# A two-layer adjacency kernel: the first row pair's halves interleaved, x centred on ScalarE, the last norms rearranged

## The chip, the cores and the metric

One core of a Trainium2 chip (trn2). The metric is the device time of one execution in microseconds. It does not include the host.

## The reference

`x` and `h` are 8192 x 128, `adj` is 8192 x 8192 with positive entries, all float32.

```python
x = layernorm(x + 0.9 * (adj @ x) + 0.1 * h)
fc = x @ W + b
d = sum(adj, axis=1)
dinv = 1 / (sqrt(d) + 1e-8)
out = layernorm(x + (adj * dinv[:, None] * dinv[None, :]) @ fc)
```

The second product can only begin on columns whose rows have been through the first norm, and it uses the same `adj` again.

## The kernel before, in words

**Tiling.** `adj` is cut into blocks of 512 rows by 1024 columns (2 MB). The rows come in 16 halves, two for each of 8 row pairs; the columns in 8 chunks, and chunk c of x is loaded once (512 KB). A step is one block; it is two batches of 512 columns (`PER_CHUNK` = 2), so 200 steps are 400 batches. For a batch VectorE turns the block with 32x32 transposes (`turn`, L384, and L389 into PSUM on even batches), ScalarE rounds three of its four slices to the fp32r type (`heighten`, L529, L533), GpSimd subtracts to get the remainders (`lower`, L672; `low_of_psum`, L372, on VectorE), and TensorE multiplies: one slice in full fp32 (L820), then three slices as high and low parts (L829, L841). `low` lies over `turned`; four slots exist (`SLOTS`), so VectorE can be up to four batches ahead of TensorE.

**x.** Each chunk is centred first: VectorE sums each row (L361), adds minus the mean (L363) and sets the last column to one (L367), so that this column of the product gives the row sum d. ScalarE copies and rounds (L516, L517), GpSimd takes the remainder (L663).

**Order of the work.** `plan` writes out the list of steps. A FIRST visit multiplies one half of rows with x; as soon as a chunk c below its own has its y (the scaled dense output), its block serves x and y at once (`known`, two targets). MID visits add second-layer blocks that were not known yet and store the partial sum in DRAM; LAST visits do the rest of the second layer, add the stored part with an identity matmul (L804) and end in the output. The 64 last batches are LAST visits, all with one target.

**Stages.** All engines walk the same list of batches. After batch n they call `beside(n)`, which does the stages that are due: `due(kind, n, stage)` names the visit whose end plus `stage` is n; its rank is its place among the visits of its kind, by their ends. For FIRST visits, ending at e: copy of the sums at e+2 (`EVACUATE`, L540) and four transposes on TensorE (L850), row sum and residual at +4, +5, moments at +6 (L409, L413), scales on VectorE (L418, L420, L422) and `normalise` on ScalarE (L566) at +7, transposes back (L868) at +7, dense layer (L874) at +9, the part for the second layer at +10, bias and y at +11 and +12, store of the part at +12, load of the next h at +14. For LAST visits: copy and transposes (L595, L862) at +2 into `nat` or `side` in turn, moments at +3, `last_deviation` on ScalarE (L607) also at +3, scales (L473, L475) and `last_normalise` (L615) at +4, the store from GpSimd's queue (L722) at +6. `meanvar`, `rstd` and `shift` are small SBUF tiles; one `meanvar` serves all.

**PSUM.** Five accumulator banks `acc`, one bank each for `turned_ps`, `nat` and `side`. FIRST visits use banks 0 and 1 by turns (their y part 2 and 3), MID visits bank 4, LAST visits the bank that has been free longest (`bank_before`, `bank_free`).

**Loads.** `adj_in` has three slots (`RING`). SP's queue loads two of the four partition groups of a block (L326), ScalarE's queue the other two, three steps ahead. All of x but half of chunk 0 is loaded from SP's queue (L331). Residual, h, parts and outputs go through GpSimd's queue.

Of the kernel before, what the change touches and what calls it, by code (L numbers as in the profile page):

```python
# [41 lines left out]
STORE_PART = 12  # L42
LOAD_H = 14

# [7 lines left out]
LAST_STATS = 3  # L52
LAST_SCALES = 4
LAST_STORE = 6
# [18 lines left out]
def plan(chunks):  # L73
# [4 lines left out]
    for i in range(chunks):  # L78
# [26 lines left out]
    for r, half in ((2, 0), (1, 0), (2, 1), (1, 1), (3, 0), (3, 1), (chunks - 1, 0), (chunks - 1, 1)):  # L105
        steps += last(r, half)
# [3 lines left out]
def bass_adj_resnorm(nc, x, adj, h, w, b, out):  # L110
# [24 lines left out]

    def due(kind, n, stage):

        return [rank[v] for v in ended[kind] if end_batch[v] + stage == n]
# [5 lines left out]
                        if m == 0 or before > firsts_before[m - 1]}  # L144

# [14 lines left out]
    def bank(v):  # L160
        return rank[v] % 2 if visits[v][0] == FIRST else MID_BANK if visits[v][0] == MID else last_bank[v]
# [13 lines left out]
    with ExitStack() as ctx:  # L175
# [37 lines left out]
        x_sum = sb("x_sum", [P, 2, SLICES])  # L213
        acc_sb = sb("acc_sb", [P, TILES, P])
# [11 lines left out]
        meanvar = sb("meanvar", [P, TILES, 2])  # L226
# [12 lines left out]
        part = h_in[:, :, :].rearrange("p t f -> p (t f)")  # L239
        mid_part = normed[:, :, :].rearrange("p t f -> p (t f)")  # L240

# [25 lines left out]
        x_centred = sem("x_centred")  # L267
# [50 lines left out]
        out_stored = [sem(f"out_stored{t}") for t in range(2)]  # L318

# [16 lines left out]
        def _(sp):  # L336
            load_x(sp, (0, 1), 0)
# [4 lines left out]
            load_adj(sp, (0, 1), 1)  # L342
            load_x(sp, range(QUADS), 2)
            load_adj(sp, (0, 1), 2)
            load_x(sp, range(QUADS), 3)
            for n in range(TOTAL):
                if n % PER_CHUNK == PER_CHUNK - 1:
                    q = n // PER_CHUNK + RING
                    if q < LOADS:
                        sp.wait_ge(turned_ready, n + 1)  # L350
                        load_adj(sp, (0, 1), q)
                    if q + 1 < CHUNKS:
                        load_x(sp, range(QUADS), q + 1)
            for t in range(2):
                sp.wait_ge(out_stored[t], LOAD * (BLOCKS // 2))

        @block.vector
        def _(dve):
            def centre(c):
# [6 lines left out]
                dve.wait_ge(x_shifted, c + 1)  # L366
                nc.vector.memset(x_raw[:, c, :, F - 1], 1.0).then_inc(x_centred, 1)  # L367
# [39 lines left out]
            def moments(of, bn_done, done, k):  # L407
# [4 lines left out]
                for t in range(TILES):  # L412
                    last = nc.vector.bn_aggr(meanvar[:, t, :], bn[:, t, :])  # L413
# [11 lines left out]
            def sum_part(e):  # L425
# [3 lines left out]
                into = part.rearrange("f (a s r) -> f a s r", a=QUADS, s=TILES)  # L429
                if first_known[ended[FIRST][e]] is None:  # L430
                    nc.vector.tensor_copy(into, turned_x1).then_inc(part_summed, 1)
# [31 lines left out]
            def last_moments(f):  # L463
                dve.wait_ge(last_turned, f + 1)
                if f > 0:
                    dve.wait_ge(last_std_ready, f)
                moments(last_nat[f % 2], last_bn_ready, last_stats_ready, f)

            def last_scales(f):
# [5 lines left out]
                nc.vector.scalar_tensor_tensor(shift[:, :], meanvar[:, :, 0], -1.0, rstd[:, :],  # L475
                                               ALU.mult, ALU.mult).then_inc(last_shift_ready, 1)

            def beside(n):
                for e in due(FIRST, n, RESIDUAL):
                    add_residual(e)  # L480
                for e in due(FIRST, n, STATS):
                    dve.wait_ge(pre_ready, e + 1)
                    moments(nat, bn_ready, stats_ready, e)
# [16 lines left out]
            centre(0)  # L500
            centre(1)
# [416 lines left out]
```

## Time and profile before

| | |
|---|---|
| runs | 1688.75, 1689.64, 1693.49 us; median 1689.64 |
| the profiled execution | 1687.45 us, its span 1685.7 us |
| busy, share of the span | PE 94%, POOL 78%, DVE 73%, ACT 44% |
| chain that ended last | PE 81%, DVE 8%, DMA 6% |
| moved | 450.09 MB, mean 267 GB/s |

The span is the time from the first to the last instruction in the trace. PE is TensorE (its weight loads are shown apart), DVE VectorE, ACT ScalarE, POOL GpSimd. The page also cuts the span into 40 slices of 42 us and gives each engine's busy tenths: PE starts with 2, 6, 8, 8, stays at 9 until the last four slices and ends with 8, 8, 9, 5.

### The profile page before, as it was taken

The page shows a single profiled execution, that of the slowest core. Times are in us where ns is not written, and L with a number is a line of the kernel's source. Part 1 is how long each engine was busy: PE and PEld are TensorE (multiplying, and loading weights), DVE is VectorE, ACT ScalarE, POOL GpSimd, SP SyncE. Part 2 cuts the span into 40 slices and gives each one's busy share as a digit, 9 for nine tenths or more (in the row PEclk, how much of TensorE's full clock was granted, in tenths as well). Part 3 has the DMA queues.
Part 4 walks back from the last instruction along what each step waited for, and adds up shares of the span by engine and source line. Part 5 has one row for each costly group of instructions (what it writes and reads, how often), then busy time and mean ns, then how long its engine had stood idle before and what let it go on. Part 6 is the DMA issues. An engine that isn't in the chain of part 4 may idle for free.

```text
span 1685.7 us, 17286 instructions
## 1 busy us (share of the span) xinstructions
PE 1591.4 (94%) x5984; PEld 1109.1 (66%) x5984; DVE 1228.4 (73%) x1361; ACT 741.0 (44%) x1098; POOL 1315.8 (78%) x664
## 2 busy tenths in 40 slices
PE   2688999999999999999999999999999999998895
PEld 1455667776777777777777777777767777665563
DVE  4978888878676666656585767767766767988885
ACT  2345555444444443434353444434334434555554
POOL 3788999888777677666687878777877777898886
PEclk9799999999999999999999999999999999998987
DMA  9999999999999999999999999999999999999991
GB/s 239 226 274 317 301 316 326 300 283 291 266 260 263 248 247 245 224 235 227 223 275 268 291 259 314 270 288 243 284 259 248 279 276 265 323 338 278 287 280 45
DMA packets 441462, 450.09 MB, mean 267 GB/s; under 512 B 17184, under 2 KB 435232, under 8 KB 441376
## 3 DMA queue, kind: packets, MB, share of 16 engines
q1 hardware_dynamic: 219648, 213.81, 51.5%
q10 hardware_dynamic: 211744, 210.00, 49.4%
q0 software_dynamic: 9984, 25.18, 5.2%
q8 instruction: 48, 0.79, 0.2%
q14 instruction: 38, 0.31, 0.1%
HBM read 438.44 MB, written 10.49 MB: 266 GB/s over the span
## 4 chain that ended last, share of the span: by engine, by line
PE 81%; DVE 8%; DMA 6%; issue 2%; POOL 1%; SPq 1%; ACT 1%; ACTq 0%; POOLq 0%; DVEq 0%
PE acc L829 37%; PE acc L820 23%; PE acc L841 18%; DMA adj_in<-in_adj_dram 5%; DVE turned L384 4%; DVE x_raw L363 1%; POOL low L672 1%; PE acc L804 1%; SPq L331 1%; PE nat L874 1%; DMA x_raw<-in_x_dram 1%; DVE turned_ps L389 1%; DVE bn L409 0%; PE side L868 0%; ACT high L529 0%
## 5 line engine op out<-in xcount | busy, mean ns | idle before, releaser
L672 POOL TENSOR_TENSOR low<-turned,high 128x1024 fp32r<-128x1024 f32 (+1 forms) x400 | 1171.8, 2947 | 315.1 <-ACT high L529 313.6
L384 DVE STREAM_TRANSPOSE turned<-adj_in 128x1536 f32<-128x1536 f32 (+1 forms) x400 | 814.1, 2035 | 348.6 <-PE acc L841 300.7
L529 ACT CAST high<-turned 128x1024 fp32r<-128x1024 f32 (+1 forms) x400 | 505.8, 1264 | 810.1 <-PE acc L829 490.1
L829 PE MATMUL acc<-high,x_split 128*128 128x512 f32 x1728 | 606.9, 466 | 3.9 <-ACT high L529 3.8
L829 PEld LDWEIGHTS acc<-high,x_split 128*128 128x128 f32 x1728 | 332.7, 194 | 209.4 <-issue 113.5
L829 PE MATMUL acc<-high,y_split 128*128 128x512 f32 x1344 | 429.2, 427 | 0.0
L820 PE MATMUL acc<-turned,x_full 128*128 128x512 f32 x576 | 304.7, 611 | 67.1 <-DVE turned L384 66.9
L829 PEld LDWEIGHTS acc<-high,y_split 128*128 128x128 f32 x1344 | 252.7, 188 | 103.3 <-issue 48.8
L841 PE MATMUL acc<-low,x_split 128*128 128x512 f32 x864 | 282.8, 394 | 3.7 <-POOL low L672 3.7
L820 PE MATMUL acc<-turned,y_full 128*128 128x512 f32 x448 | 229.5, 594 | 0.0
L841 PE MATMUL acc<-low,y_split 128*128 128x512 f32 x672 | 226.6, 391 | 0.1
L841 PEld LDWEIGHTS acc<-low,x_split 128*128 128x128 f32 x864 | 163.6, 190 | 41.5 <-POOL low L672 5.0
L820 PEld LDWEIGHTS acc<-turned,x_full 128*128 128x128 f32 x576 | 105.4, 192 | 94.1 <-issue 71.0
L841 PEld LDWEIGHTS acc<-low,y_split 128*128 128x128 f32 x672 | 125.9, 188 | 29.0 <-POOL low L672 1.3
L389 DVE STREAM_TRANSPOSE turned_ps<-adj_in 128x512 f32<-128x512 f32 x200 | 136.7, 684 | 0.0
L372 DVE TENSOR_TENSOR low<-turned_ps,high 128x512 fp32r<-128x512 f32 x200 | 130.3, 652 | 0.1
L820 PEld LDWEIGHTS acc<-turned,y_full 128*128 128x128 f32 x448 | 83.2, 189 | 61.6 <-issue 53.8
L533 ACT CAST high<-turned_ps 128x512 fp32r<-128x512 f32 x200 | 115.6, 578 | 0.0
L663 POOL TENSOR_TENSOR x_split<-x_raw,x_split 128x384 fp32r<-128x384 f32 x16 | 15.7, 1000 | 36.5 <-ACT x_split L517 36.5
L678 POOL DMA_DIRECT2D h_in<-in_L_gnn_h_dram x64 | 34.9, 552 | 5.5 <-issue 2.8
L722 POOL DMA_DIRECT2D out_dram<-normed x64 | 34.8, 550 | 2.9 <-ACT normed L615 2.9
L678 POOL DMA_DIRECT2D resid<-in_x_dram x64 | 34.9, 552 | 0.0
(66 smaller groups left out, 510.0 us busy)
## 6 DMA issues: line engine op xcount, KB each, us to landing
adj_in<-in_adj_dram SPq DMA_DIRECT2D x400, 512.0 KB, 9.0
adj_in<-in_adj_dram ACTq DMA_DIRECT2D x400, 512.0 KB, 11.4
resid<-in_x_dram POOLq DMA_DIRECT2D x64, 64.0 KB, 6.9
h_in<-in_L_gnn_h_dram POOLq DMA_DIRECT2D x64, 64.0 KB, 6.7
part_scratch<-h_in POOLq DMA_DIRECT2D x16, 256.0 KB, 6.9
part_in<-part_scratch POOLq DMA_DIRECT2D x16, 256.0 KB, 6.9
out_dram<-normed POOLq DMA_DIRECT2D x64, 64.0 KB, 5.9
x_raw<-in_x_dram SPq DMA_DIRECT2D x30, 128.0 KB, 11.5
```

Source lines behind the costliest of these rows:

```text
L331: eng.dma_start(x_raw[a * QUAD:(a + 1) * QUAD, c, :, :], x_v[c, a]).then_inc(x_loaded[c], 16)
L372: nc.vector.tensor_tensor(low[t][:, SPLITS, :], turned_ps[:, :], high[:, n % HIGHS, SPLITS - 1, :].bitcast(F32), ALU.subtract).then_inc(lo ...
L384: nc.vector.transpose(turned[t][:, 0:m, :].rearrange("p s (g r) -> p s g r", r=QUAD), view[:, k * BATCH:k * BATCH + m, :, :]).then_inc(tur ...
L389: nc.vector.transpose(turned_ps[:, :].rearrange("p (g r) -> p g r", r=QUAD), view[:, k * BATCH + m, :, :]).then_inc(turned_ps_ready, 1)
L529: nc.scalar.copy(high[:, n % HIGHS, parts, :], turned[t][:, 1:1 + parts.stop, :]).then_inc(high_ready, 1)
L533: nc.scalar.copy(high[:, n % HIGHS, SPLITS - 1, :], turned_ps[:, :]).then_inc(high_ps_ready, 1)
L672: nc.gpsimd.tensor_tensor(low[t][:, 1:1 + parts.stop, :], turned[t][:, 1:1 + parts.stop, :], high[:, n % HIGHS, parts, :].bitcast(F32), AL ...
L678: pool.dma_start(tile[a * QUAD:(a + 1) * QUAD, :, :], source[i, half, a]).then_inc(loaded, 16)
L722: pool.dma_start(outt_v[i, half, a], last_normed[f % 2][a * QUAD:(a + 1) * QUAD, :, :]).then_inc(out_stored[f % 2], 16)
L820: nc.tensor.matmul(to, full[:, k, :], turned[t][:, 0, :], start=begins_here, stop=False)
L829: last = nc.tensor.matmul(to, split[:, k * SPLITS + s, u, :], high[:, n % HIGHS, s, :], start=False, stop=False)
L841: last = nc.tensor.matmul(to, split[:, k * SPLITS + s, 0, :], low[t][:, 1 + s, :], start=False, stop=ends and s == SPLITS - 1)
```

## The change

Four things, by the diff:

- Row pair 0 is done in one pass: its two halves take turns, chunk by chunk, so a chunk of x is needed every second step. In row pair 1 the steps on chunks without y come first and the known ones later. Norms of FIRST visits are kept at least 8 batches apart (`SPACING`, `begin_last`).
- x: VectorE only sums and sets the ones; ScalarE scales the sums to a shift and adds it with eight activations of 128 x 127 per chunk. Each queue loads half of every chunk; the work on chunk c stands after batch 4c-3. At the start the first block comes ahead of chunk 1.
- FIRST norms: the moments lie in PSUM (`side`). Until the first MID visit the part is built in `normed` and no longer in `h_in`, so the next h is loaded earlier; the part is stored at +11.
- LAST norms: moments at +5 in the visit's own accumulator bank, scales and `last_normalise` at +6, store at +7. A bank is given to the next visit when the shift is ready. The order of the last visits is (2,0), (2,1), (1,0), (3,0), (3,1), (7,0), (7,1), (1,1) instead of (2,0), (1,0), (2,1), (1,1), (3,0), (3,1), (7,0), (7,1), where (1, x) takes four batches and the others two. The last four outputs are stored from SP's queue.

```diff
-STORE_PART = 12
+STORE_PART = 11
+SPACING = 8
-LAST_STATS = 3
-LAST_SCALES = 4
-LAST_STORE = 6
+LAST_STATS = 5
+LAST_SCALES = 6
+LAST_STORE = 7
+BY_SP = 12
@@ plan
-    for i in range(chunks):
+    visits += [(FIRST, i, half) for i in range(2) for half in range(2)]
+    steps += [(half, c, False) for c in range(chunks) for half in range(2)]
+    light = list(range(1, chunks))
+    steps += [(2, c, False) for c in light] + [(3, c, False) for c in light[:3]] + [(2, 0, True)]
+    steps += [(3, c, False) for c in light[3:]] + [(3, 0, True)]
+    for i in range(2, chunks):
...
-    for r, half in ((2, 0), (1, 0), (2, 1), (1, 1), (3, 0), (3, 1), (chunks - 1, 0), (chunks - 1, 1)):
+    for r, half in ((2, 0), (2, 1), (1, 0), (3, 0), (3, 1), (chunks - 1, 0), (chunks - 1, 1), (1, 1)):
@@ stages, banks
+    begin_last = dict(enumerate(end_batch))
+    for u, v in zip(ended[FIRST], ended[FIRST][1:]):
+        begin_last[v] = max(end_batch[v], begin_last[u] + SPACING)
     def due(kind, n, stage):
-        return [rank[v] for v in ended[kind] if end_batch[v] + stage == n]
+        return [rank[v] for v in ended[kind] if begin_last[v] + stage == n]
+    FIRST_IN_H = min(behind for behind in mid_behind_first.values())
     def bank(v):
-        return rank[v] % 2 if visits[v][0] == FIRST else MID_BANK if visits[v][0] == MID else last_bank[v]
+        if visits[v][0] == FIRST:
+            return MID_BANK if rank[v] == 2 else rank[v] % 2
+        return MID_BANK if visits[v][0] == MID else last_bank[v]
+    def new_x(n):
+        c = n // (2 * PER_CHUNK) + 1
+        return c if n % (2 * PER_CHUNK) == 1 and c < CHUNKS else None
+        def part_of(e):
+            return mid_part if e < FIRST_IN_H else h_in[:, :, :].rearrange("p t f -> p (t f)")
+        meanvar = moments_in(side)
+        def last_meanvar(f):
+            return moments_in(acc[bank(ended[LAST][f])])
@@ SP's queue
+            load_x(sp, (0, 1), 1)
+            load_adj(sp, (0, 1), 1)
+            load_adj(sp, (0, 1), 2)
...
-            load_x(sp, range(QUADS), 1)
...
-                    if q + 1 < CHUNKS:
-                        load_x(sp, range(QUADS), q + 1)
+                if new_x(n) and new_x(n) + 1 < CHUNKS:
+                    load_x(sp, (0, 1), new_x(n) + 1)
+            for f in range(BY_SP, BLOCKS):
+                store_out(f)
@@ VectorE
-                nc.vector.scalar_tensor_tensor(x_raw[:, c, :, :],
-                                               x_sum[:, c % 2, :].unsqueeze(2).to_broadcast((P, SLICES, F)), -1.0 / F,
-                                               x_raw[:, c, :, :], ALU.mult, ALU.add).then_inc(x_shifted, 1)
...
-                moments(last_nat[f % 2], last_bn_ready, last_stats_ready, f)
+                moments(last_nat[f % 2], last_meanvar(f), last_bn_ready, last_stats_ready, f)
@@ ScalarE, prepare(c)
+                act.wait_ge(x_summed, c + 1)
+                nc.scalar.activation(x_shift[:, c % 2, :], x_sum[:, c % 2, :], ACT.Copy,
+                                     scale=-1.0 / F).then_inc(x_shift_ready, 1)
+                act.wait_ge(x_shift_ready, c + 1)
+                for s in range(SLICES):
+                    last = nc.scalar.activation(x_raw[:, c, s, 0:F - 1], x_raw[:, c, s, 0:F - 1], ACT.Identity,
+                                                bias=x_shift[:, c % 2, s:s + 1])
...
             load_x(act, (2, 3), 0)
-            for q in range(RING):
-                load_adj(act, (2, 3), q)
+            load_adj(act, (2, 3), 0)
+            load_x(act, (2, 3), 1)
+            load_adj(act, (2, 3), 1)
             act.wait_ge(eps_ready, 1)
             act.wait_ge(row_ready, 1)
             prepare(0)
-            prepare(1)
+            load_adj(act, (2, 3), 2)
...
+                if new_x(n):
+                    prepare(new_x(n))
+                    if new_x(n) + 1 < CHUNKS:
+                        load_x(act, (2, 3), new_x(n) + 1)
@@ ScalarE, normalise(e) and last_normalise(f)
+                elif e > 0:
+                    act.wait_ge(part_stored, 16 * e)
...
-                if f >= 2:
+                if 2 <= f < BY_SP + 2:
                     act.wait_ge(out_stored[f % 2], LOAD * (f // 2))
+                elif f >= BY_SP + 2:
+                    act.wait_ge(out_stored_sp[f % 2], LOAD * ((f - BY_SP) // 2))
@@ GpSimd, load_h(e)
-                if e > 0:
+                if e > FIRST_IN_H:
                     pool.wait_ge(part_stored, 16 * e)
+                elif e > 0:
+                    pool.wait_ge(pre_ready, e)
@@ TensorE, bank_free(n)
-                        pe.wait_ge({FIRST: acc_copied, MID: mid_summed, LAST: last_copied, PART: part_summed}[reader],
+                        pe.wait_ge({FIRST: acc_copied, MID: mid_summed, LAST: last_shift_ready, PART: part_summed}[reader],
```

## Rows read from the trace of the kernel before

**Rows 1.** Windows: PE, PEld, DVE, ACT, POOL busy us, PE clock, DMA share, GB/s

```profile
26.00:98.00 72.00, 50.38 (x134) 31.77 (x135) 67.28 (x45) 26.43 (x33) 54.08 (x35) 0.81 1.14 220
200.00:300.00 100.00, 98.90 (x383) 69.09 (x383) 85.68 (x102) 52.02 (x81) 92.33 (x44) 1.00 1.10 321
1490.00:1667.00 177.00, 158.11 (x546) 102.32 (x545) 151.16 (x220) 99.90 (x186) 152.97 (x104) 0.92 0.89 257
```

**Rows 2.** Timeline: start us, us, engine, line; VectorE at 24 to 42, ScalarE at 0 to 26

```profile
24.19 1.77 DVE L384 STREAM_TRANSPOSE turned<-adj_in 128x1536 f32<-128x1536 f32 x1
...
41.21 8.31 DVE L363 SCALAR_TENSOR_TENSOR x_raw<-x_sum,x_raw 128x1024 f32<-128x1024 f32 x1
...
1.70 9.54 ACTq L326 DMA_DIRECT2D adj_in<-in_adj_dram  x6
...
12.64 0.40 ACT L516 COPY x_full<-x_raw 128x256 f32<-128x256 f32 x1
```

**Rows 3.** Groups (page, by form): busy us, mean ns of one, idle before, releaser

```profile
L363 DVE SCALAR_TENSOR_TENSOR x_raw<-x_sum,x_raw 128x1024 f32<-128x1024 f32 x8 | 28.8, 3597 | 0.3
...
L475 DVE SCALAR_TENSOR_TENSOR shift<-meanvar,rstd 128x4 f32<-128x4 f32 x16 | 32.1, 2005 | 0.5
...
L372 DVE TENSOR_TENSOR low<-turned_ps,high 128x512 fp32r<-128x512 f32 x200 | 130.3, 652 | 0.1
...
L672 POOL TENSOR_TENSOR low<-turned,high 128x1536 fp32r<-128x1536 f32 x200 | 700.2, 3501 | 248.6 <-ACT high L529 247.8
...
L672 POOL TENSOR_TENSOR low<-turned,high 128x1024 fp32r<-128x1024 f32 x200 | 478.6, 2393 | 66.5 <-ACT high L529 65.8
...
L549 ACT ACTIVATE side<-nat 128x127 f32<-128x127 f32 x64 | 15.4, 288 | 0.5
...
L529 ACT CAST high<-turned 128x1024 fp32r<-128x1024 f32 (+1 forms) x400 | 505.8, 1264 | 810.1 <-PE acc L829 490.1
...
L533 ACT CAST high<-turned_ps 128x512 fp32r<-128x512 f32 x200 | 115.6, 578 | 0.0
...
L517 ACT CAST x_split<-x_raw 128x768 fp32r<-128x768 f32 x8 | 6.6, 827 | 0.0
...
L663 POOL TENSOR_TENSOR x_split<-x_raw,x_split 128x384 fp32r<-128x384 f32 x16 | 15.7, 1000 | 36.5 <-ACT x_split L517 36.5
...
L722 POOL DMA_DIRECT2D out_dram<-normed x64 | 34.8, 550 | 2.9 <-ACT normed L615 2.9
```

**Rows 4.** DMA: SP's queue q1 at 30 to 40, all at 60 to 80, 110 to 130, 1460 to 1500

```profile
q1 hardware_dynamic: 2537, 1.96, 111.0%
...
DMA packets 5401, 4.60 MB, mean 230 GB/s; under 512 B 200, under 2 KB 5400, under 8 KB 5400
...
DMA packets 6403, 6.37 MB, mean 319 GB/s; under 512 B 197, under 2 KB 6402, under 8 KB 6402
...
DMA packets 13466, 13.58 MB, mean 340 GB/s; under 512 B 427, under 2 KB 13400, under 8 KB 13464
```

**Rows 5.** Timeline of VectorE: the turns of batches 30 and 64

```profile
155.33 1.78 DVE L384 STREAM_TRANSPOSE turned<-adj_in 128x1536 f32<-128x1536 f32 x1 [0.21 <-DMA adj_in<-in_adj_dram]
...
273.64 1.78 DVE L384 STREAM_TRANSPOSE turned<-adj_in 128x1536 f32<-128x1536 f32 x1 [1.79 <-DMA adj_in<-in_adj_dram]
```

**Rows 6.** Waits, 1490 to 1667: total us, times, longest us

```profile
POOL low L672 <- ACT high L529: 23.8, 9, 3.9
...
DVE bn L409 <- PE side L862: 20.8, 7, 4.3
```

**Rows 7.** Timeline of VectorE in the last norms

```profile
1568.08 4.40 DVE L475 SCALAR_TENSOR_TENSOR shift<-meanvar,rstd 128x4 f32<-128x4 f32 x1
```

**Rows 8.** Groups: the dense layer on TensorE

```profile
L874 PE MATMUL nat<-w_sb,acc_sb 128*128 128x128 f32 x128 | 16.9, 275 | 0.0
```

**Rows 9.** Timeline of VectorE after the last batch

```profile
1667.99 0.89 DVE L409 BATCH_NORM_STATS2 bn<-nat 128x6 f32<-128x128 f32 x4 [1.47 <-PE nat L862]
...
1671.39 0.89 DVE L409 BATCH_NORM_STATS2 bn<-side 128x6 f32<-128x128 f32 x4 [0.81 <-PE side L862]
```

More of the change, by code:

```diff
@@ L318, in bass_adj_resnorm @@
         out_stored = [sem(f"out_stored{t}") for t in range(2)]
+        out_stored_sp = [sem(f"out_stored_sp{t}") for t in range(2)]
         def load_adj(eng, quads, q):
@@ L336, in _, with store_out @@
         def _(sp):
+            def store_out(f):
+                _, i, half = visits[ended[LAST][f]]
+                sp.wait_ge(last_normed_ready, f + 1)
+                for a in range(QUADS):
+                    sp.dma_start(outt_v[i, half, a],
+                                 last_normed[f % 2][a * QUAD:(a + 1) * QUAD, :, :]).then_inc(out_stored_sp[f % 2], 16)
             load_x(sp, (0, 1), 0)
             load_adj(sp, (0, 1), 0)
+            load_x(sp, (0, 1), 1)
+            load_adj(sp, (0, 1), 1)
+            load_adj(sp, (0, 1), 2)
             sp.dma_start(w_sb[:, :], w).then_inc(const_loaded, 16)
             sp.dma_start(b_sb[:, :], b.rearrange("(a n) -> a n", a=1).to_broadcast((P, F))).then_inc(const_loaded, 16)
-            load_x(sp, range(QUADS), 1)
[L342 to L345, printed above, removed]
             for n in range(TOTAL):
@@ L412, in moments @@
                 for t in range(TILES):
-                    last = nc.vector.bn_aggr(meanvar[:, t, :], bn[:, t, :])
+                    last = nc.vector.bn_aggr(to[:, t, :], bn[:, t, :])
                 last.then_inc(done, 1)
@@ L428, in sum_part @@
                 turned_x1 = acc_sb[:, :, :].rearrange("f s (a r) -> f a s r", a=QUADS)
-                into = part.rearrange("f (a s r) -> f a s r", a=QUADS, s=TILES)
+                into = part_of(e).rearrange("f (a s r) -> f a s r", a=QUADS, s=TILES)
                 if first_known[ended[FIRST][e]] is None:
-                    nc.vector.tensor_copy(into, turned_x1).then_inc(part_summed, 1)
+                    nc.vector.tensor_copy(into, side[:, :].rearrange("f (s a r) -> f a s r", a=QUADS,
+                                                                     s=TILES)).then_inc(part_summed, 1)
                 else:
@@ L474, in last_scales @@
                 dve.wait_ge(last_rstd_ready, f + 1)
-                nc.vector.scalar_tensor_tensor(shift[:, :], meanvar[:, :, 0], -1.0, rstd[:, :],
+                nc.vector.scalar_tensor_tensor(shift[:, :], last_meanvar(f)[:, :, 0], -1.0, rstd[:, :],
                                                ALU.mult, ALU.mult).then_inc(last_shift_ready, 1)
@@ L540, in copy_sums @@
                 nc.scalar.activation(acc_sb[:, :, :].rearrange("f s (a r) -> f s a r", a=QUADS),
-                                     acc[e % 2][:, :].rearrange("f (a s r) -> f s a r", a=QUADS, s=TILES),
+                                     acc[bank(ended[FIRST][e])][:, :].rearrange("f (a s r) -> f s a r", a=QUADS, s=TILES),
                                      ACT.Copy, scale=by_row[:, 0:1]).then_inc(acc_copied, 1)
@@ L606, in last_deviation @@
                     d = place(ended[LAST][f]) * TILES + t
-                    last = nc.scalar.activation(std[:, t:t + 1], meanvar[:, t, 1:2], ACT.Sqrt, bias=eps_all[:, d:d + 1])
+                    last = nc.scalar.activation(std[:, t:t + 1], last_meanvar(f)[:, t, 1:2], ACT.Sqrt, bias=eps_all[:, d:d + 1])
                 last.then_inc(last_std_ready, 1)
@@ L691, in store_part @@
                 pool.wait_ge(part_summed, e + 1)
-                pool.dma_start(part_d[place(ended[FIRST][e])], part).then_inc(part_stored, 16)
+                pool.dma_start(part_d[place(ended[FIRST][e])], part_of(e)).then_inc(part_stored, 16)
             def load_mid(m):
@@ L789, in bank_free @@
                 if n == first_batch[v]:
-                    if kind == FIRST and rank[v] > 1:
+                    if kind == FIRST and rank[v] > 2:
                         pe.wait_ge(acc_copied, rank[v] - 1)
@@ L809, in highs @@
                 t = n % SLOTS
-                if v == 0 and k == 0:
+                if visits[v] == (FIRST, 0, 0) and k == 0:
                     pe.wait_ge(x_full_ready, c + 1)
```

52 lines of the change are left out of this document (26 added, 26 removed).

## The prediction

> **What bounds the kernel now.** I read the page first, then the windows, the timelines of both ends, and the groups by form. The profiled execution took 1687.45 us; its span is 1685.7, 1.75 less. The median of the runs is 1689.64, 2.19 above that execution: I make the sum against 1687.45 and add the 2.19 at the end.
>
> The page's slices show TensorE full for almost the whole middle and thin at both ends; the windows say how thin [rows 1]. From 26 to 98 us PE runs 134 matmuls in 72 us, while 200 to 300 holds 383. From 1490 to 1667 it runs 546 in 177; at the middle's rate (98.90 us for 383) those take 141. A batch with one target has 11 matmuls, so 2.84 us at that rate and 5.7 a step of two batches. The middle is bound by PE's own work, which the change leaves alone: time can come only from the two ends.
>
> **The start.** The first turn of an adjacency block begins at 24.19 [rows 2], because VectorE first centres chunk 1. Then each step of row pair 0 brings a new chunk of x. VectorE's centring (L363) takes 8.31 us beside GpSimd's subtraction [rows 2] and 28.8 in all for eight [rows 3]; VectorE is busy 67.28 of 72 us [rows 1]. All x behind chunk 0 goes through SP's queue: from 30 to 40 us that queue (q1) carries 2537 packets [rows 4]. Both queues together move 5401 packets in 20 us at 60 to 80, but 6403 at 110 to 130, where no x is loaded [rows 4]. So adjacency step 15 (batch 30) is turned at 155.33 and step 32 at 273.64, 6.96 us a step between them [rows 5].
>
> **The end.** Here the final norms sit among batches of one target each; from batch 359 to the last there are 41. GpSimd works 152.97 of the 177 us [rows 1] and waits 23.8 for ScalarE's high copies; VectorE waits 20.8 for the transposes of a finished tile in `side` [rows 6], since the statistics stand only 3 batches behind a visit's end and PE is not there yet. The other cause: L475, four elements wide, takes 4.40 us at 1568.08, while GpSimd subtracts [rows 7], and 32.1 in all for sixteen [rows 3].
>
> **The change, part by part.**
> *Start.* Until batch 31 the queues must bring 16 adjacency steps of 2048 packets (2 MB in 1 KB rows) and 8 chunks of 1024 (512 KB in 512-byte rows): 40,960, with residual, h and constants about 41,500. That is as before. What changes is who paces it: a chunk is needed every second step, each queue carries half of x, and chunk 1 no longer stands ahead of the first turn. At 320 packets per us (6403 in 20) a pair of steps, 5120 packets, is 16.0 us. The other engines per pair, by [rows 3]: GpSimd 2 x (2.39 + 3.50) + 2 x 1.00 = 13.8; ScalarE 4 x 1.26 + 2 x 0.58 = 6.2 for the highs, 1.2 for the copy [rows 2] and cast of x, plus the centring. ScalarE's activation over 128x127 with SBUF as its source is not in the trace. Nearest is L549, 288 ns each from PSUM; eight would be 2.3 us. I take 3.0, since a small instruction's start is not fully in its busy time, and 4 as the bad end. With the shift and the semaphores ScalarE needs 10.8 of 16. GpSimd waits about 1.5 us per pair behind sum, shift and centring: 15.3, still inside 16.0. VectorE loses L363 for good and keeps the sum. So step 15 lands at 2 + 41,500/320 = 132, 23 us sooner. From this goes block 0's norm on PE: it lay under the transfers of row pair 0 and now lies in row pair 1, which PE fills. Its dense part is 16.9/16 = 1.06 us [rows 8], its two sets of four transposes together about as much: 2.1, with GpSimd's issues beside it 3. **Term: -20.** Ends: 0 (at 270 packets per us, as at 60 to 80, step 15 lands at 156) and -31 (at 337, as at 1460 to 1500 [rows 4], and nothing lost to the norm).
> *ScalarE's queue.* It now issues 2 x loads per chunk. Its six adjacency issues at 1.70 took 9.54 us [rows 2], so an issue into a full queue blocks the high copies behind it, by up to 4 us a pair. It blocks just when transfers are the limit; uncovered, it adds to the slower rival. The third ring slot's load goes behind `prepare(0)`, so the first copy of x starts near 8 us instead of 12.64 and PE near 16: inside the term.
> *Middle.* The part buffer in `normed`, the earlier h loads and the store one batch sooner change only the order on GpSimd's queue; its issues stay as many, and PE's lead of up to four batches covers it: 0. Without cover, a load of four issues costs 2.2 us [rows 3]. The spacing of 8 batches keeps norms 0 and 1 apart. The new wait of normalise on the part store asks for a transfer issued 4 batches, some 12 us, before: 0.
> *End.* Statistics at +5 come when PE has passed the transposes: VectorE's 20.8 us of waits go. With `meanvar` in PSUM L475 has one SBUF input. The nearest form with one input in PSUM is L372, whose 200 have a mean of 652 ns [rows 3]; it shows no such stretching, so I take 0.2 us for L475, with today's mean of 2.0 as the bad end. VectorE falls from 151 us busy to about 122. Late next is GpSimd: 21 x 3.50 + 20 x 2.39 = 121, 12 stores at 4 x 0.55 and 12 part loads at 0.55 make 154, before and after alike, since ranks 0 to 11 still store from there. PE needs 141; the transfers (20 steps of 2.1 MB, 6.3 MB of parts and outputs) about 142 at 340 GB/s [rows 4]. With three within 15 us of the bound I give GpSimd back two thirds of its 23.8 us. **Term: -16**, ends 0 and -22. Inside it are new waits: a bank is freed by the shift instead of the copy, and for the visit of (6,1) that is the batch in which it starts (0.5 us of PE); and where visits end two batches apart, PE's transposes of rank f stand in the batch of ScalarE's normalise of rank f-2, four times about 0.5 us.
> VectorE's access to PSUM is dearer by the Trainium skill (Perfetto Trace Analysis, "Optimizing Scalar/DVE Operations"): about 125 ns of overhead against 60 on SBUF. By that, four aggregations and one shift cost 0.3 us more per norm, an estimate of 5 us over 16; were VectorE the bound, the term would be -11. No aggregation into PSUM is in the trace of before, so none of its rows bears this out or not.
> *Tail.* Now ranks 14 and 15 both run behind the last main matmul: statistics at 1667.99 and again at 1671.39 [rows 9]. After the change rank 14 has ended four batches earlier and one chain is left: 3.4 us less at best. SP's issues I price as POOL's. **Term: -2.5**, ends 0 and -4.
>
> Sum: 1687.45 - 38.5 = 1648.95; with 2.19, **1651 us**.
>
> **The rivals.**
> *x costs by its packets, on whichever queue.* 270 packets per us holds while x is loaded; SP's queue alone did 254 [rows 4], and splitting it wins nothing. Start 0, rest -18.5: 1671. For it: the rate rises just when x ends. Against: VectorE, not the queues, was full then. The Trainium skill says so too (DMA: Bandwidth & Descriptors, "Issuing engines are not separate DMA queues"): transfers started on several engines interleave on the same 16, and only issue time is saved; the 254 of one queue beside the 270 of two agree with that rule, the 320 later do not speak of x at all. Chance 0.15.
> *The end only moves its stall.* The transposes behind the normalise of rank f-2, and GpSimd's stores in bursts, keep 13 of the 16 us: 1664. Chance 0.12.
> *Row pair 1 gives back.* It now runs ten light steps in a row, and where a step takes 6.96 us of transfers and norms PE's 5.7 cannot be used: 10 us back, 1661. Chance 0.08.
> *Slower: x in the way of the ring.* VectorE and ScalarE both stand still for x in mid-step, so ring slots come free late and the transfers idle meanwhile. Each pair is then 16.0 plus the chain of sum 1.2, shift and centring 3.2, copies 1.2 and GpSimd's 2.0, 23.6 us; eight pairs from 12 us on end at 201, where step 16 now starts at 155.3 + 7 = 162: +39 - 18.5, 1710. It decides from 21.1 us a pair, where 12 + 8P passes 162 + 18.5. Against: three slots deep, the queues hold about 19 us of transfers when a chunk is waited for. Chance 0.05.
> Start and end both failing (1687): 0.03. The forecast has 0.57.
>
> **How the numbers follow.** About 0.3%, 5 us, can be told from no change. All cases but the last two are faster: 0.92; same 0.03; slower 0.05. The range runs from the good ends (-31, -20, -3: 1636) to just past the packet rival, 1675.
>
> **What would show it.** Right: first matmul near 16 us; batch 30 turned near 132; L363 gone and its eight activations at 0.3 to 0.4 us; batch 64 turned near 253; no wait of the statistics on transposes; the shift at 0.2 us; GpSimd's idle behind 1465 or so under 10 us; the last main matmul 16 us above what the start gave. Wrong: a pair of steps above 18 us, x or ring waits while the queues idle, or final batches still at 4.3 us each.

## The result and the profile after

| | before | changed |
|---|---|---|
| median of four runs | 1690.97 us | 1636.53 us |
| lowest and highest | 1688.75, 1693.49 | 1631.05, 1639.10 |
| profiled execution, its span | 1687.45, 1685.7 | 1638.88, 1637.1 |

The ratio is 0.9665, with a 95% interval from 0.9645 to 0.9685. Forecast were 1651 us and a range down to 1636: the direction and the places were right, the size was too small. The median of 1636.53 lies at the lower edge of that range; by the ratio the time is 1634 us beside the 1690.97 of before, below the edge.

The page's busy line and two rows of its slices, changed kernel:

```profile
PE 1570.5 (96%) x5984; PEld 1100.0 (67%) x5984; DVE 1174.5 (72%) x1353; ACT 756.0 (46%) x1170; POOL 1308.1 (80%) x648
...
PE   2989899999999999999999999999999999999997
...
POOL 5999989888787777767587779687776787799997
```

PE now starts with 2, 9, 8, 9, 8 and stays at 9 up to the last slice but one; GpSimd is at 9 in four of the last five. The windows of the changed kernel, with the same columns as [rows 1]:

```profile
26.00:98.00 72.00, 63.67 (x218) 43.09 (x219) 51.63 (x45) 43.03 (x73) 64.00 (x35) 0.98 1.12 308
...
200.00:300.00 100.00, 98.64 (x384) 68.92 (x383) 83.30 (x103) 51.15 (x84) 89.96 (x46) 1.00 1.10 308
...
1472.00:1627.00 155.00, 146.30 (x552) 96.81 (x551) 125.67 (x230) 97.04 (x192) 152.74 (x102) 1.00 0.99 297
```

218 matmuls where [rows 1] had 134, VectorE down from 67 to 52 us busy; the middle is the same; at the end 552 matmuls take 155 us instead of 546 in 177, and GpSimd works 152.74 of the 155. The clock granted to TensorE, the column behind POOL's, is 0.98 and 1.00 at the two ends, where it was 0.81 and 0.92. There TensorE had waited more; no run separates what the clock gives from what the shorter waits give.

For where the time went I take the starts of VectorE's turns as milestones. These are differences of start times in the two traces, in us:

| stretch | before | changed | difference | forecast |
|---|---|---|---|---|
| start to the turn of batch 32 | 162.5 | 136.3 | -26.2 | -23 |
| batches 32 to 64 (row pair 1) | 111.1 | 118.3 | +7.2 | +3 |
| 64 to 336 (the middle) | 1131.8 | 1133.1 | +1.3 | 0 |
| 336 to 358 | 79.1 | 78.6 | -0.5 | 0 |
| 358 to the end of the last lower | 182.0 | 160.3 | -21.7 | -16 |
| from there to the end of the span | 19.2 | 10.5 | -8.7 | -2.5 |
| sum | 1685.7 | 1637.1 | -48.6 | -38.5 |

The turns of batches 30 and 64, which answer to [rows 5], and the first matmul, in the timeline of the changed kernel:

```profile
128.73 1.78 DVE L427 STREAM_TRANSPOSE turned<-adj_in 128x1536 f32<-128x1536 f32 x1 [0.75 <-DMA adj_in<-in_adj_dram]
...
254.61 1.78 DVE L427 STREAM_TRANSPOSE turned<-adj_in 128x1536 f32<-128x1536 f32 x1 [2.27 <-DMA adj_in<-in_adj_dram]
...
29.11 2.05 PE L880 MATMUL acc<-turned,x_full 128*128 128x512 f32 x2 [29.11 <-DMA b_sb<-in_L_gnn_b_dram]
```

TensorE starts at 29.1 and not near 16, which was not foreseen: it waits once for W and b before its first matmul, and their loads now stand behind the third block on SP's queue, in the kernel before behind the first. And row pair 1 gives 7 us back, where the sum had 3. Its waits, changed kernel, 128 to 260 us:

```profile
DVE turned L427 <- DMA adj_in<-in_adj_dram: 18.1, 8, 4.8
...
PE nat L910 <- DVE y_split L497: 3.8, 1, 3.8
```

Groups of the changed kernel that answer to [rows 3]: the centring on ScalarE, the aggregation into `side` and into an accumulator bank, the last shift, and the stores left on GpSimd.

```profile
L559 ACT ACTIVATE x_raw<-x_raw,x_shift 128x127 f32<-128x127 f32 x64 | 19.6, 388 | 0.3
...
L456 DVE BATCH_NORM_AGGREGATE side<-bn 128x2 f32<-128x6 f32 x64 | 6.2, 166 | 0.5
...
L456 DVE BATCH_NORM_AGGREGATE acc<-bn 128x2 f32<-128x6 f32 x64 | 6.2, 165 | 0.6
...
L517 DVE SCALAR_TENSOR_TENSOR shift<-acc,rstd 128x4 f32<-128x4 f32 x16 | 2.6, 162 | 0.6
...
L780 POOL DMA_DIRECT2D out_dram<-normed x48 | 26.2, 553 | 0.0
```

Waits from 1466 to 1622 us; [rows 6] had 23.8 for the same wait of GpSimd:

```profile
POOL low L728 <- ACT high L579: 1.5, 3, 0.8
```

### The profile page after: what moved, and what is told of

Its sections match the earlier page's. It is cut to its first block, busy times and chain, and to the rows that moved or that the text cites. A ratio compares the mean times of both kernels' runs of the same rounds, so it can differ in the third digit from the quotient of the medians.

```text
span 1637.1 us, 17354 instructions
## 1 busy us (share of the span) xinstructions
PE 1570.5 (96%) x5984; PEld 1100.0 (67%) x5984; DVE 1174.5 (72%) x1353; ACT 756.0 (46%) x1170; POOL 1308.1 (80%) x648
## 4 chain that ended last, share of the span: by engine, by line
PE 74%; POOL 9%; DMA 9%; DVE 4%; ACT 2%; issue 1%; SPq 1%; POOLq 0%; ACTq 0%; DVEq 0%
PE acc L889 34%; PE acc L880 21%; PE acc L901 17%; POOL low L728 7%; DMA adj_in<-in_adj_dram 5%; DMA x_raw<-in_x_dram 3%; DVE turned L427 2%; POOL out_dram L780 2%; ACT x_raw L559 1%; PE nat L934 1%; DMA b_sb<-in_L_gnn_b_dram 1%; SPq L365 1%; ACT high L579 0%; DVE x_sum L408 0%; PE nat L910 0%
## 5 line engine op out<-in xcount | busy, mean ns | idle before, releaser
L889 PE MATMUL acc<-high,x_split 128*128 128x512 f32 x1728 | 598.7, 461 | 9.8 <-ACT high L579 9.8
L889 PEld LDWEIGHTS acc<-high,x_split 128*128 128x128 f32 x1728 | 326.5, 190 | 205.4 <-issue 116.9
L880 PE MATMUL acc<-turned,x_full 128*128 128x512 f32 x576 | 297.0, 597 | 31.9 <-DMA b_sb<-in_L_gnn_b_dram 29.1
L889 PEld LDWEIGHTS acc<-high,y_split 128*128 128x128 f32 x1344 | 253.0, 188 | 103.4 <-issue 48.6
L415 DVE TENSOR_TENSOR low<-turned_ps,high 128x512 fp32r<-128x512 f32 x200 | 131.1, 656 | 23.9 <-ACT high L583 23.8
L880 PEld LDWEIGHTS acc<-turned,x_full 128*128 128x128 f32 x576 | 105.2, 190 | 54.7 <-issue 29.1
L486 DVE SCALAR_TENSOR_TENSOR nat<-nat,dinv_all,b_sb 128x128 f32<-128x128 f32 x64 | 18.1, 351 | 25.1 <-PE nat L934 25.1
```

The costliest lines, as they stand in the source:

```text
L415: nc.vector.tensor_tensor(low[t][:, SPLITS, :], turned_ps[:, :], high[:, n % HIGHS, SPLITS - 1, :].bitcast(F32), ALU.subtract).then_inc(lo ...
L486: last = nc.vector.scalar_tensor_tensor(nat[:, t, :], nat[:, t, :], dinv_all[:, d:d + 1], b_sb[:, :], ALU.mult, ALU.add)
L880: nc.tensor.matmul(to, full[:, k, :], turned[t][:, 0, :], start=begins_here, stop=False)
L889: last = nc.tensor.matmul(to, split[:, k * SPLITS + s, u, :], high[:, n % HIGHS, s, :], start=False, stop=False)
```

## The experiments

Ratios are to the kernel before, in runs on the same chip. Spans differ by several us between executions of the same code. The stage times below are from one trace each; in six traces with the same code up to there (the changed kernel twice and the four runs that alter only its end), batches 32 to 64 took from 110.7 to 120.5 us, so I read nothing under 5 us from that stretch. Batch 30 was turned at 125.3 to 131.6 in these six, and batch 64 at 243.5 to 257.7. The last stretch is steady: 159.4 to 160.3 in all kernels that leave it alone.

### The tail: who stores the last outputs

```diff
-BY_SP = 12
+BY_SP = 16
```

> The changed kernel with all outputs stored from GpSimd's queue again. From the last lower's end to the end of the span the trace of before shows 19.2 us and the changed one 10.5. Theory Q (GpSimd's queue itself costs at the end: before, the last bytes land at 1679.7 and the span ends at 1685.7): the stretch goes back to about 17, with some 6 us of nothing behind the last byte, total +6 to +7 us over the changed kernel. Rival C (what was won is the overlap of rank 14's norm with the last lower, whoever stores): the stretch stays within 1.5 us of 10.5, total +0 to +1.5.

```diff
+BY_SP = 12        # in the kernel before: ranks 12 to 15 from SP's queue
...
```

> The kernel before with only the last four outputs stored from SP's queue. Theory Q: 5.5 to 8 us less than before (about 1684), no gap behind the last byte. Rival C: at most 2 us less, since ranks 14 and 15 still run one behind the other.

| | last lower to end of span | last byte to end of span | ratio | interval |
|---|---|---|---|---|
| before | 19.2 us | 6.7 us | | |
| before, last four by SP | 12.6 | 0.7 | 0.9964 | 0.9947 to 0.9981 |
| changed | 10.5 | 0.9 | 0.9665 | 0.9645 to 0.9685 |
| changed, all by GpSimd | 17.7 | 6.8 | 0.9713 | 0.9681 to 0.9745 |

The queue is worth 6.6 us in the one and 7.2 in the other; the overlap of rank 14, what is left between 19.2 and 17.7 or 12.6 and 10.5, is 1.5 to 2.1. Theory Q holds, and the column on the last byte shows where: the pause behind the last byte follows the queue in both kernels. The trace of the changed kernel with all stores by GpSimd shows where the time lies. First its last store in the timeline, then the GB/s of 1620 to 1690 us in 40 slices of 1.75 us:

```profile
1633.19 2.17 POOL L779 DMA_DIRECT2D out_dram<-normed  x4 [0.39 <-ACT normed L668]
...
GB/s 37 0 0 61 127 112 37 112 112 38 0 0 0 0 0 0 0 0 0 0 0 0 0 0 0 0 0 0 0 0 0 0 0 0 0 0 0 0 0 0
```

The last bytes fall in the tenth slice, before 1637.5 (a finer window puts them before 1636.25), and the span ends at 1643.0, 10.1 us after the last activation. In the changed kernel the last norm's activations begin at 1631.98, end at 1633.5, and the span ends 3.6 us later:

```profile
1631.98 1.51 ACT L669 ACTIVATE normed<-side,shift,rstd 128x128 f32<-128x128 f32 x4 [0.44 <-DVE shift L517]
```

What the program waits for in those 6 to 7 us behind the last byte is not in the trace; that it follows from the last stores being GpSimd's is shown by the two swaps, one in each direction.

### The last norms: moments, stages, order

```diff
         def last_meanvar(f):
-            return moments_in(acc[bank(ended[LAST][f])])
+            return mv_sb                     # [P, TILES, 2] in SBUF
...
+                if f > 0:                    # VectorE, last_moments(f)
+                    dve.wait_ge(last_std_ready, f)
```

> The changed kernel with the last norms' moments in SBUF, stages as changed (5, 6, 7). Theory S (the stages did it; GpSimd is the bound and VectorE has slack): the shift takes 1 to 4.5 us beside GpSimd again, but the 41 last batches grow by no more than 3 us, total +0 to +3. Rival P (the shift's stretching is what held the last batches): +8 to +14 us.

```diff
-LAST_STATS, LAST_SCALES, LAST_STORE = 5, 6, 7
+LAST_STATS, LAST_SCALES, LAST_STORE = 3, 4, 6
```

> The changed kernel with moments in PSUM but the old stages (3, 4, store at 6). Theory S: statistics wait 2 to 4 us for the transposes again, GpSimd idles, total +12 to +20. Rival P: the shift is short, so the last batches stay near their new pace, total +0 to +6.

The third run makes both edits and restores the old order of the last visits (and the wait that the SBUF moments need):

```diff
-    for r, half in ((2, 0), (2, 1), (1, 0), (3, 0), (3, 1), (chunks - 1, 0), (chunks - 1, 1), (1, 1)):
+    for r, half in ((2, 0), (1, 0), (2, 1), (1, 1), (3, 0), (3, 1), (chunks - 1, 0), (chunks - 1, 1)):
```

> The changed kernel with the last norms as before in three ways at once: moments in SBUF, stages 3, 4, 6, and the old order of the last visits; the start and the four outputs from SP stay changed. From the turn of batch 358 to the end of the last lower the kernel before took 182.0 us, the changed one 160.3, moments alone undone 167.2, stages alone undone 163.2. If the two causes added up, undoing both gives 170. Theory M (each of them alone is mostly hidden under GpSimd's work, together they stop VectorE): 176 to 183. The difference to the changed kernel in total then is +16 to +22 us.

| | batch 358 to the last lower's end | GpSimd waits for the highs | GpSimd busy | VectorE busy plus its waits for the transposes |
|---|---|---|---|---|
| before | 182.0 us | 24.0 us | 157.9 us | 156.3 + 22.9 = 179.2 us |
| changed | 160.3 | 1.5 | 158.4 | 130.8 |
| moments in SBUF | 167.2 | 8.9 | 158.0 | 161.7 |
| old stages | 163.2 | 4.5 | 158.4 | 128.9 + 26.6 = 155.5 |
| both, and the old order | 182.8 | 24.3 | 158.3 | 157.1 + 23.0 = 180.1 |

The ratios were 0.9701 (0.9674 to 0.9727), 0.9668 (0.9644 to 0.9692) and 0.9799 (0.9760 to 0.9838). S missed both its forecasts (at most 3 us for the SBUF moments, 12 or more for the old stages); P met the second and missed the first. The parts give 6.9 and 2.9 us when undone singly, and 22.5 together with the order, as theory M had it. The shift of the run with SBUF moments, and the waits from 1468 to 1631 us of the one with old stages, show that each cause is fully back in its run:

```profile
L520 DVE SCALAR_TENSOR_TENSOR shift<-mv_sb,rstd 128x4 f32<-128x4 f32 x16 | 37.8, 2363 | 0.5
```

```profile
DVE bn L452 <- PE nat L922: 14.8, 8, 5.2
DVE bn L452 <- PE side L922: 11.8, 7, 2.7
```

37.8 us of shifts instead of 2.6 cost 6.9; 26.6 us of waits for transposes cost 2.9. The last two columns of the table say why the parts do not add up. GpSimd needs 158 us in all five, and the stretch is the larger of the two columns plus 2 to 6 us. Changed, VectorE has 28 us to spare. Either cause alone takes it to 155.5 or 161.7, beside GpSimd's 158; both together go past that by 22, and then nearly every us counts. TensorE is busy 152 to 163 us in these stretches and is the larger in none. The order of the visits was not undone by itself. The columns do not need it for the last 13 us, but its part is not shown.

### The start: queues, centring, constants, spacing

The changed kernel was run again as a partner.

> The changed kernel itself, as the partner of the three runs beside it and as a second execution to look at: in the executions seen so far the turn of batch 64 came at 243 to 258 us with the same code up to there. Every theory: 0.963 to 0.970 of before.

It gave 0.9658 (0.9625 to 0.9691), with batch 30 turned at 131.6. All x by SP:

```diff
-            load_x(sp, (0, 1), 1)
+            load_x(sp, range(QUADS), 1)
...
-            load_x(act, (2, 3), 1)
...
-                    load_x(sp, (0, 1), new_x(n) + 1)
+                    load_x(sp, range(QUADS), new_x(n) + 1)
...
-                        load_x(act, (2, 3), new_x(n) + 1)
```

> The changed kernel with all of x behind chunk 0 loaded from SP's queue again, in the new order. Theory B (half of x on each queue is what lifts the rate): a pair of steps goes from 14.4 to 16 us or more, batch 30 turned 8 to 15 us later. Rival D (the rate was held by VectorE's centring and the order, not by the queue): batch 30 turned within 3 us, total within 3 us.

Here W and b landed later as well, so the pair was made again with W and b early, which is shown alone further down.

> All of x behind chunk 0 from SP's queue as in the run that did this before, but with W and b early, so that both kernels of the pair (this and the one with W and b early alone) start TensorE near 16 us. Theory B (balance of the queues): batch 30 turned 8 to 13 us later than the 121.3 of the partner. Rival: the 12.7 us of the earlier pair came from b landing later (first matmul at 34.8 against 29.0), and this pair differs by less than 5.

The constants moved ahead, alone:

```diff
             load_adj(sp, (0, 1), 0)
+            sp.dma_start(w_sb[:, :], w)...
+            sp.dma_start(b_sb[:, :], b...)...
             load_x(sp, (0, 1), 1)
             load_adj(sp, (0, 1), 1)
             load_adj(sp, (0, 1), 2)
-            sp.dma_start(w_sb[:, :], w)...
-            sp.dma_start(b_sb[:, :], b...)...
```

> The changed kernel with W and b loaded right behind the first block instead of behind the third. In the changed kernel TensorE's first matmul waits for b until 29.1 us although the first lows are ready at about 19. Theory W (the wait fills the four slots, VectorE stands from 26 to 37, the ring is full and transfers idle): first matmul near 16 to 17 us, batch 30 turned 5 to 9 us sooner, total -3 to -8 us. Rival T (transfers set the pace of row pair 0 and work ahead in the ring): batch 30 within 2 us, total 0.

| | first matmul | batch 30 turned | ratio | interval |
|---|---|---|---|---|
| changed, again | 29.0 | 131.6 | 0.9658 | 0.9625 to 0.9691 |
| all x by SP | 34.8 | 144.3 | 0.9797 | 0.9738 to 0.9856 |
| W, b early | 16.4 | 121.3 | 0.9641 | 0.9615 to 0.9667 |
| W, b early, all x by SP | 15.3 | 144.9 | 0.9762 | 0.9736 to 0.9788 |

Half of x on each queue is worth 12.7 us at batch 30 with late constants (12.7 to 19.0 against the six traces) and 23.6 with early ones. Rival D and the rival of the second pair are out. Theory B holds in its direction; its 8 to 13 us for the second pair were too few. From 80 to 100 us with early constants, all x by SP (first fence) moves its packets unevenly; with both queues sharing (second fence) they run level:

```profile
DMA packets 6133, 5.51 MB, mean 275 GB/s; under 512 B 222, under 2 KB 6133, under 8 KB 6133
...
q1 hardware_dynamic: 4063, 3.46, 76.1%
q10 hardware_dynamic: 2070, 2.05, 37.0%
```

```profile
DMA packets 7367, 6.79 MB, mean 339 GB/s; under 512 B 256, under 2 KB 7364, under 8 KB 7364
...
q1 hardware_dynamic: 3699, 3.39, 55.5%
q10 hardware_dynamic: 3665, 3.36, 55.0%
```

With late constants the same stretch tells less: 289 GB/s with all x by SP, 297 and 328 in the two traces of the changed kernel. And level counts are not enough: from 74 to 78 us of the first kernel each queue carries 596 packets, SP's nearly all of x and ScalarE's of `adj`, and both together move 223 GB/s. What makes the rate fall is not in the traces. Nor is the rate set apart from a later landing of x: from 60 to 128 us VectorE waits 14.8 us for x with all of it by SP and 8.0 in the changed kernel (late constants in both).

Early constants start TensorE 12.6 us sooner. Batch 30 is turned at 121.3 to 122.3 in the four kernels that have them and x on both queues (this one and three further down) and at 125.3 to 131.6 in the six traces without, 3 to 10 us sooner (theory W, whose 5 to 9 lie inside); the ratios alone do not separate.

Centring on VectorE in the new order, `prepare` without its activations:

```diff
+                nc.vector.scalar_tensor_tensor(x_raw[:, c, :, :],
+                                               x_sum[:, c % 2, :].unsqueeze(2).to_broadcast((P, SLICES, F)), -1.0 / F,
+                                               x_raw[:, c, :, :], ALU.mult, ALU.add).then_inc(x_shifted, 1)
...
```

> The changed kernel with x centred on VectorE again, in the new order and with the new loads. Theory V (the stretched centring on VectorE is a cause of its own): it takes 3 to 8 us beside GpSimd and batch 30 is turned 8 or more us later, total +5 or more. Rival O (the order alone frees the start: VectorE has about 2 us of slack per pair even with it): batch 30 within 4 us, total 0 to +3.

Batch 30 was turned at 128.5, the ratio was 0.9668 (0.9646 to 0.9690). Theory V falls: moving the centring to ScalarE gave nothing that can be measured once a chunk comes every second step. Its group:

```profile
L410 DVE SCALAR_TENSOR_TENSOR x_raw<-x_sum,x_raw 128x1024 f32<-128x1024 f32 x8 | 17.8, 2220 | 0.3
```

```diff
-SPACING = 8
+SPACING = 10
```

> The changed kernel with 10 batches between the norms of the first two visits instead of 8. In the changed kernel TensorE stands 3.8 us at norm 1's transposes, because norm 0 must have left the bank `nat` two batches later. Theory N (that wait is what row pair 1 lost): the wait goes and batches 32 to 64 take 3 to 4 us less than the changed kernel's. Rival T (transfers set the pace there): no change beyond the 3 us by which executions differ.

TensorE's wait for `y_split` is gone, batches 32 to 64 took 112.9 us, the ratio was 0.9644 (0.9628 to 0.9660). That is 2 to 5 us less than the two traces of the changed kernel, but the traces with the changed kernel's code up to there span 110.7 to 120.5. Inconclusive by itself.

### Is GpSimd the bound at the end?

All sixteen outputs from SP's queue, each at its own stage inside the loop, with W and b early:

```diff
-BY_SP = 12
+BY_SP = 0
...
-            for f in range(BY_SP, BLOCKS):
-                store_out(f)
+                for f in due(LAST, n, LAST_STORE):     # in SP's loop over the batches
+                    store_out(f)
```

> The changed kernel with W and b early and all sixteen outputs from SP's queue. If GpSimd's own work is the bound of the last batches (154 us of the 160), the twelve stores of 2.17 us that leave it shorten the stretch from batch 358 to the last lower's end by 10 to 18 us, until TensorE (141) or the transfers (142) stop it; total 0.955 to 0.960 of before. Rival: transfers are as much the bound, and the stretch falls by less than 4 us.

Neither forecast had the stretch grow, and it grew to 175.1 us, ratio 0.9682 (0.9647 to 0.9717). The DMA view from 1500 to 1560 us:

```profile
DMA packets 16849, 16.12 MB, mean 269 GB/s; under 512 B 778, under 2 KB 16584, under 8 KB 16845
...
q1 hardware_dynamic: 9637, 8.18, 59.7%
q10 hardware_dynamic: 6883, 6.83, 45.1%
```

SP's queue carries the excess, and the whole load moves at 269 GB/s. VectorE waits 23.3 us for blocks there, in the changed kernel 3.8. So the transfers hid the answer. Two more kernels. One joins early constants and ten batches of spacing:

> The changed kernel with W and b early and 10 batches between the first two norms. The two alone gave 0.9641 and 0.9644 of before where the changed kernel gave 0.9658 beside one of them. If they add up (the first moves the start of TensorE from 29 to 16 us, the second takes a wait in row pair 1): 0.959 to 0.963, batch 30 turned near 121 and batch 64 near 239 to 244. Rival (transfers take up what either gives): 0.964 to 0.966.

The other adds to that all outputs off GpSimd, half by each hardware queue:

```diff
-                for a in range(QUADS):
+                for a in (0, 1):                       # SP
...
+                for f in due(LAST, n, LAST_STORE):     # ScalarE, beside(n)
...
+                    act.wait_ge(last_normed_ready, f + 1)
+                    for a in (2, 3):
+                        act.dma_start(outt_v[i, half, a], ...).then_inc(out_stored_sp[f % 2], 16)
```

> The same with all outputs taken off GpSimd's queue and split evenly, two of four pieces by SP and two by ScalarE. With all of them on SP's queue the last stretch grew from 160 to 175 us, its queue carrying 9637 packets against 6883 from 1500 to 1560. Theory G (GpSimd's 154 us are the bound, and only the unequal queues hid that): GpSimd's own share falls to 128 us and the stretch from batch 358 to the last lower's end to 145 to 152. Rival H (the hardware queues have no room, whatever the split): 158 or more.

| | batch 358 to the last lower's end | ratio | interval | median |
|---|---|---|---|---|
| early and ten | 160.2 us | 0.9614 | 0.9598 to 0.9629 | 1628.54 us |
| outputs balanced | 146.6 | 0.9536 | 0.9519 to 0.9553 | 1614.91 |

The first meets the forecast for a sum (0.959 to 0.963). But its batches 32 to 64 took 113.2 us, and with early constants alone 112.8, so a part of the spacing in it is not shown. In the second theory G holds: 13.6 us less in the stretch, and its window shows the next bound:

```profile
1459.00:1605.00 146.00, 145.91 (x565) 100.41 (x563) 127.09 (x232) 98.43 (x194) 130.50 (x55) 1.00 1.02 324
```

PE is busy 145.91 of 146 us, GpSimd 130.50. From 1500 to 1560 the two queues carry 10865 and 10872 packets there:

```profile
DMA packets 22222, 21.36 MB, mean 356 GB/s; under 512 B 1033, under 2 KB 21833, under 8 KB 22217
...
q1 hardware_dynamic: 10865, 9.86, 51.5%
q10 hardware_dynamic: 10872, 9.87, 51.5%
```

How long SP's queue stood idle for want of a free slot in these 60 us, with all outputs by SP (first line) and with them halved (second):

```profile
SPq L365 <- DVE turned L429: 0.6, 2, 0.4
...
SPq L365 <- DVE turned L429: 25.3, 9, 5.4
```

With all outputs on it SP issues without a pause, and four of its issues of `adj` take 12.08 us at 1512; with the outputs halved four take 8.13 at 1507. Whether long issues starve the queue or a full queue makes the issues long, the two runs do not separate.

This kernel beats both: 4.6% under before, 1.3% under the changed one's ratio.

## Why the prediction was right or wrong

**What bounds the kernel, and where time can come from.** Right. The middle changed by 1.3 us of 1132, all the rest lies at the two ends.

**The start, -20.** Right in this pair of traces, by errors that met: at the turn of batch 64 the gain was 19.0 us. It is not a steady size. In the traces with the code of before that turn came at 273.6 and 279.1, in the six with that of the changed kernel at 243.5 to 257.7, so the gain lies between 16 and 36. Before batch 32 it was 26.2 against 23. Of the 26.6 at batch 30, 10.7 lie ahead of the first turn (13.50 where it was 24.19) and 15.9 in the pace behind it. I had 320 packets per us and measured 7166 in 20 us at 60 to 80, 358. The price by packets was wrong: by bytes the rate hardly changes, 328 GB/s there and 319 in the row that my 320 came from. The first matmul near 16 us missed; I had put W and b under "constants" and overlooked that TensorE waits for them ahead of everything. That wait is worth 3 to 10 us at batch 30. The first copy of x missed too, at 13.22 and not near 8. Row pair 1 gave back 7 and not 3; in the six traces it takes 110.7 to 120.5 us, before 111.1 and 113.7, so this one is unsteady as well.

**The causes named for the start.** The share of x on SP's queue was a true one (12.7 and 23.6 us). VectorE's stretched centring is none in the new order: undone, it changes nothing (128.5 against 125.3 to 131.6). I had read a VectorE busy 67 of 72 us as a cause of its own. It may have been one as long as every step brought a chunk: no run has the old order with the centring on ScalarE, and none has the new order undone alone, so what the order gave stays open. The activation's price, 3.0 us for eight, stands beside 2.44 for eight in the timeline of the changed kernel (388 ns each in the groups; they overlap):

```profile
10.75 2.44 ACT L559 ACTIVATE x_raw<-x_raw,x_shift 128x127 f32<-128x127 f32 x8
```

**The packet rival** did not happen: 358 packets per us with x among them. The 270 that I read as the rate of two queues was that of two uneven ones, 3588 packets on SP's and 1812 on ScalarE's. The Trainium skill (DMA: Bandwidth & Descriptors, "Issuing engines are not separate DMA queues") lets splitting save issue time alone, and calls that time usually small. Here splitting gave much. In the kernel with all outputs by SP and in the one with them halved GpSimd issues no output, and from 1500 to 1560 us the first moves 269 GB/s over uneven queues, the second 356 over even ones. SP issues without a pause in the first, so the runs do not show whether more than issue time was saved.

**The end, -16: mis-sized.** It was 21.7. The mechanism was as written: statistics' waits gone, shift 0.16 us, GpSimd late next. The step that failed is "I give GpSimd back two thirds of its 23.8 us": it got all but 1.5 back, and its 154 us of work was the whole stretch within 7. I took a third off because TensorE (141) and the transfers (142) were near; by my sums they lay 13 and 12 us below it, and the trace of the changed kernel has TensorE busy 146.3 us of a window in which GpSimd works 152.7. The new waits inside the term (bank freed by the shift, transposes behind rank f-2's normalise) did not reach GpSimd. The aggregation into PSUM takes 165 ns, and in the kernel before, into SBUF, it took 157:

```profile
L413 DVE BATCH_NORM_AGGREGATE meanvar<-bn 128x2 f32<-128x6 f32 x128 | 12.2, 157 | 1.1
```

By an estimate from the Trainium skill's overheads (Perfetto Trace Analysis, "Optimizing Scalar/DVE Operations", about 125 ns for PSUM beside 60 for SBUF) it would have been 65 ns dearer; the trace shows 8. For the shift of the first norms it shows nothing: 163 ns from SBUF in the kernel before, 162 from PSUM.

**The tail, -2.5: mis-sized, outside its own bounds.** It was 8.7. The overlap of rank 14 gave 1.5 to 2.1 as forecast. The failing step is "SP's issues I price as POOL's": I priced the issue and not what follows it. The trace of before shows it without being asked: last normalise done at 1675.5, four issues of 0.55 us, bytes until 1679.0 and the span's end at 1685.7. I looked at issue times and landings and did not ask what the last 6.7 us were.

**Sum.** The two terms at the end brought 11.9 us more than forecast, the start 1.0 less, the middle cost 0.8: 1647.2 - 11.9 + 1.0 + 0.8 = 1637.1 of span. The rest up to the medians, about 6 us, is that the profiled execution of before lies below its median and that of the changed kernel above. The steps above are from one trace each.

**The range.** Its lower end took 20 and 3 us for the end and the tail, though the terms' own ends were -22 and -4, and 31 for the start, where 337 packets per us give 30. With the ends as stated it would have begun at 1633, just below the 1634. The tail went beyond its end all the same.

**The rivals.** The one in which the end only moves its stall, the slower one and the packet one did not happen. Row pair 1 did give back in this trace, 4 us more than in the sum and not the rival's 10.

## What to carry to other kernels

Look at each hardware queue's packets, not only at the sum: in both places tried here two queues with unequal loads moved less than two equal ones, and moving a part of the load to the queue that had less won 13 to 29 us. Before you take a third off an engine's idle time, add up what every other engine must do in the stretch: GpSimd got 22.3 of its 23.8 us back, because no other total in the stretch reached GpSimd's own. Ask what each of two causes gives alone and what both give together; if they sit on one engine, compare its total with that of the bound. Account for everything between the last useful instruction and the end of the span before you price a change to the last store.

## What the runs showed that was not expected

- Stores issued last from GpSimd's queue leave 6.7 and 6.8 us between the last byte and the end of the span, from SP's queue 0.7 and 0.9.
- Rows of 512 bytes go faster by count than rows of 1 KB: with early constants 7838 packets in 20 us at 60 to 80 with x among them, 392 per us, and 13466 in 40 without [rows 4], 337 per us. By bytes the two are alike, 334 and 340 GB/s.
- One queue alone does not fill the rate: at 30 to 40 us of the kernel before, SP's queue carries 2537 of 2624 packets and 204 GB/s move. At 62 to 65 us of the changed kernel the two carry 527 and 525 in 3 us, and 348 GB/s move.
- Two causes of waiting in VectorE's time, 26.6 us of waits and 35 us of longer shifts, cost 2.9 and 6.9 us singly and, with the order of the visits, 22.5 together.
